# A token tower with two attentions and eight experts: the first attention written out for all 64 sequences, its start and two handovers reordered

### Which function is being tuned?

```python
h = tok(x, ids_1003, ids_5, mask, tables, pe, combine_w, combine_b)   # weighted sum of 4 looked-up rows and pe
h = h + attn(layernorm(h), qkv_w, qkv_b, proj_w, proj_b)              # 12 heads of 64: 192 -> 3*768 -> 192
h = h + ffn(layernorm(h), ...)
# ffn(x): x = x + attention(layer_norm(x))                            # 12 heads of 16
#         xn = layer_norm(x); top 2 of 8 experts by xn @ gate_w
#         return x + sum over the 2 of gate * (gelu(xn @ w1[e] + b1[e]) @ w2[e] + b2[e])
```

### What was edited?

The number of turns that `pipeline` writes out ahead of the loop in the first attention goes from 2 to `n_seq - 10` beyond the farthest distance, on all four engines. At the start of the first attention the pair table is stored from ScalarE's queue, the first sequence's gathers take another order, one bias load takes the place of two, and most of VectorE's weight splits move into the first turns. In the second attention the rows of the last sequence but one are put into the queues after those of the last. In the experts the loads and splits of the experts' weights get other distances.

```diff
--- before.py
+++ after.py
@@ -283,7 +283,7 @@
 
     wq_src, wv_src = A["L0_attn_qkv_wT"][:, 0:QK], A["L0_attn_qkv_wT"][:, QK:QK + CH * P]
     SMALL = 16 * (7 + 2 * sizes[3] - 1)
-    WIDE = 16 * 8
+    WIDE = 16 * 7
     block = nc.Block()
     with block:
 
@@ -302,15 +302,12 @@
                 if m > 0:
                     sp.dma_start(seg_rows[at:at + n_corr, :], tables[3][m, :].partition_broadcast(n_corr)).then_inc(loaded, 16)
             load_split(sp, wide_loaded, stage, wq_src, QK)
-            for r in (64, 96):
-                sp.dma_start(stage_bias[r:r + 1, :], A["L0_attn_qkv_b"][:, 0:QK]).then_inc(wide_loaded, 16)
+            sp.dma_start(stage_bias[64:97, :], A["L0_attn_qkv_b"][:, 0:QK].partition_broadcast(33)).then_inc(wide_loaded, 16)
             sp.dma_start(bias_out[:], A["L0_attn_proj_b"].partition_broadcast(P)).then_inc(wide_loaded, 16)
             sp.dma_start(bv_col[:], A["L0_attn_qkv_b"][0, QK:QK + CH * P].rearrange("(c p) -> p c", p=P),
                          allow_slow_non_contiguous=True).then_inc(wide_loaded, 16)
             sp.dma_start(stage_p[:], A["L0_attn_proj_wT"].rearrange("(c p) d -> p c d", p=P)).then_inc(wide_loaded, 16)
             load_split(sp, v_loaded, stage_v, wv_src, CH * P)
-            sp.wait_ge(cs_ready, 2)
-            sp.dma_start(cs_table, seg_rows[:]).then_inc(cs_stored, 16)
             given.load(nc, sp, A, route)
 
         @block.gpsimd
@@ -323,13 +320,15 @@
             pool.wait_ge(masks_ready, 3)
             nc.gpsimd.tensor_copy(ident16[:], ident[:]).then_inc(masks_ready, 1)
             pool.wait_ge(ids_ready, 3)
-            pool.wait_ge(cs_stored, 16)
 
             def gather(s, u):
                 waits_apart(pool, (masks_ready, 3), (first_added, s - 1), (embedded, s - 1), (base_added, s - 1))
                 nc.gpsimd.tensor_copy(ids_now[u][:], ids_all[:, 0:3, bass.ds(s, 1)].rearrange("p n o -> p (n o)")).then_inc(ids_at_hand, 1)
                 waits_apart(pool, (masks_ready, 3), (ids_at_hand, s + 1))
-                for n in (2, 0, 1):
+                start = isinstance(s, int) and s == 0
+                for n in (0, 1, 2) if start else (2, 0, 1):
+                    if start and n == 2:
+                        pool.wait_ge(cs_stored, 16)
                     nc.gpsimd.indirect_dma_start(
                         out=rows[n][u][:, :], out_offset=None, in_=sources[n],
                         in_offset=bass.IndirectOffsetOnAxis(ap=ids_now[u][:, n:n + 1].bitcast(U32), axis=0),
@@ -351,6 +350,8 @@
 
             def add_bias(s, u):
                 pool.wait_ge(y_ready, s + 1)
+                if isinstance(s, int) and s == 0:
+                    pool.wait_ge(split_step, 8)
                 nc.gpsimd.tensor_tensor(h_all[:, seq(s)], h_all[:, seq(s)], bias_out[:], ALU.add).then_inc(bias_added, 1)
 
             def turn(run):
@@ -360,7 +361,7 @@
                 run(copy_y, 1)
                 run(add_base, 0)
 
-            pipeline(pool, n_seq, turn, 2)
+            pipeline(pool, n_seq, turn, n_seq - 10)
 
 
         @block.scalar
@@ -368,15 +369,16 @@
             def to_hi(dst, src):
                 return nc.scalar.activation(dst, src, ACT.Copy, scale=W_SCALE)
 
+            act.wait_ge(cs_ready, 2)
+            act.dma_start(cs_table, seg_rows[:]).then_inc(cs_stored, 16)
             act.wait_ge(wide_loaded, WIDE)
             to_hi(w_qk.a_hi[:], stage[:, 0, :]).then_inc(weights_ready, 1)
             to_hi(w_qk.b_hi[:], stage[:, 1, :]).then_inc(weights_ready, 1)
-            to_hi(wp_hi[:], stage_p[:]).then_inc(weights_ready, 1)
-            to_hi(bqk_hi[64:65, :], stage_bias[64:65, :]).then_inc(weights_ready, 1)
-            to_hi(bqk_hi[96:97, :], stage_bias[96:97, :]).then_inc(weights_ready, 1)
+            to_hi(bqk_hi[64:97, :], stage_bias[64:97, :]).then_inc(weights_ready, 1)
             act.wait_ge(v_loaded, 48)
             to_hi(w_v.a_hi[:], stage_v[:, 0, :]).then_inc(weights_ready, 1)
             to_hi(w_v.b_hi[:], stage_v[:, 1, :]).then_inc(weights_ready, 1)
+            to_hi(wp_hi[:], stage_p[:]).then_inc(weights_ready, 1)
 
             def xt_high(s, u):
                 act.wait_ge(xt_filled, s + 1)
@@ -435,7 +437,7 @@
                 run(ot_high, 2, 0)
                 run(ot_high, 2, 1)
 
-            pipeline(act, n_seq, turn, 2)
+            pipeline(act, n_seq, turn, n_seq - 10)
 
 
         @block.vector
@@ -578,22 +580,32 @@
             nc.vector.tensor_copy(bv_wide[:], bv_col[:].unsqueeze(2).to_broadcast([P, CH, P])).then_inc(bv_widened, 1)
             dve.wait_ge(weights_ready, 1)
             to_lo(w_qk.a_lo[:], stage[:, 0, :], w_qk.a_hi[:]).then_inc(split_step, 1)
-            dve.wait_ge(weights_ready, 2)
-            to_lo(w_qk.b_lo[0:DB, :], stage[0:DB, 1, :], w_qk.b_hi[0:DB, :]).then_inc(split_step, 1)
-            dve.wait_ge(weights_ready, 5)
-            to_lo(wp_lo[:], stage_p[:], wp_hi[:]).then_inc(split_step, 1)
-            nc.vector.tensor_copy(w_qk.b_lo[64:65, :], bqk_hi[64:65, :]).then_inc(split_step, 1)
-            to_lo(w_qk.b_lo[96:97, :], stage_bias[96:97, :], bqk_hi[96:97, :]).then_inc(split_step, 1)
-
-
-            dve.wait_ge(bias_sum, 1)
-            nc.vector.tensor_tensor(bias_out[:], bank_o[0][:, 0:D], bias_out[:], ALU.add).then_inc(split_step, 1)
-            dve.wait_ge(weights_ready, 7)
-            to_lo(w_v.a_lo[:], stage_v[:, 0, :], w_v.a_hi[:]).then_inc(split_step, 1)
-            to_lo(w_v.b_lo[0:DB, :], stage_v[0:DB, 1, :], w_v.b_hi[0:DB, :]).then_inc(split_step, 1)
-            dve.wait_ge(split_step, 8)
             nc.vector.memset(stats[0][:], 0.0).then_inc(const_done, 1)
             dve.wait_ge(const_done, 1)
+
+            def lower_tail(s, u):
+                if not isinstance(s, int) or s > 0:
+                    return
+                dve.wait_ge(weights_ready, 2)
+                to_lo(w_qk.b_lo[0:DB, :], stage[0:DB, 1, :], w_qk.b_hi[0:DB, :]).then_inc(split_step, 1)
+
+            def bias_rows(s, u):
+                if not isinstance(s, int) or s > 0:
+                    return
+                dve.wait_ge(weights_ready, 3)
+                nc.vector.tensor_copy(w_qk.b_lo[64:65, :], bqk_hi[64:65, :]).then_inc(split_step, 1)
+                to_lo(w_qk.b_lo[96:97, :], stage_bias[96:97, :], bqk_hi[96:97, :]).then_inc(split_step, 1)
+
+            def later_weights(s, u):
+                if not isinstance(s, int) or s > 0:
+                    return
+                dve.wait_ge(weights_ready, 5)
+                to_lo(w_v.a_lo[:], stage_v[:, 0, :], w_v.a_hi[:]).then_inc(split_step, 1)
+                to_lo(w_v.b_lo[0:DB, :], stage_v[0:DB, 1, :], w_v.b_hi[0:DB, :]).then_inc(split_step, 1)
+                dve.wait_ge(weights_ready, 6)
+                to_lo(wp_lo[:], stage_p[:], wp_hi[:]).then_inc(split_step, 1)
+                dve.wait_ge(bias_sum, 1)
+                nc.vector.tensor_tensor(bias_out[:], bank_o[0][:, 0:D], bias_out[:], ALU.add).then_inc(split_step, 1)
 
             def turn(run):
                 run(ln_stats, 1)
@@ -608,15 +620,18 @@
                 run(ot_low, 5, 1)
                 run(minima, 3, 0)
                 run(xt_low, 2)
+                run(later_weights, 2)
                 run(ln_aggr, 1)
+                run(lower_tail, 1)
                 run(v_low, 3, 1)
                 run(minima, 3, 1)
                 run(ln_apply, 1)
+                run(bias_rows, 1)
                 run(add_output, 5)
                 run(embed, 0, 0)
                 run(embed, 0, 1)
 
-            pipeline(dve, n_seq, turn, 2)
+            pipeline(dve, n_seq, turn, n_seq - 10)
 
 
         @block.tensor
@@ -631,7 +646,7 @@
                 last = mm(bank_o[0][:, 0:D], bv_wide[:, c, :], stage_p[:, c, :], c == 0, c == CH - 1)
             last.then_inc(bias_sum, 1)
             pe.wait_ge(masks_ready, 3)
-            pe.wait_ge(const_done, 1)
+            pe.wait_ge(id_step, 16)
 
             def transpose_y(s, u):
                 pe.wait_ge(y_ready, s + 1)
@@ -643,6 +658,8 @@
             def project(s, u, j):
 
                 w = bank_w[j % 2]
+                if isinstance(s, int) and s == 0 and j in (0, 4):
+                    pe.wait_ge(split_step, 4 if j == 0 else 6)
                 if j == 0:
                     pe.wait_ge(xt_ready, 3 * s + 3)
                 elif j == 1:
@@ -707,6 +724,8 @@
 
             def project_out(t, u, j):
 
+                if isinstance(t, int) and t == 0 and j == 0:
+                    pe.wait_ge(split_step, 8)
                 pe.wait_ge(ot_lo_ready[j], t + 1)
                 dst = bank_o[0][:, 0:D]
                 for c in range(3 * j, 3 * j + 3):
@@ -735,7 +754,7 @@
                 run(weigh_values, 2, 0)
                 run(transpose_prob, 1, 0, 0)
 
-            pipeline(pe, n_seq, turn, 2)
+            pipeline(pe, n_seq, turn, n_seq - 10)
 
 
 class SecondWeights:
@@ -1036,6 +1055,13 @@
                 nc.gpsimd.tensor_copy(slot_now[w][:], slot_f[w][:]).then_inc(slot_now_ready, 1)
```

(13 more changed lines are left out.)

### What does the profiler show before the change?

One profiled execution on the slowest core, in us unless ns is written; L12 is line 12 of the kernel. 1 busy time (PEld: TensorE's weight loads), 2 busy tenths in 40 slices (PEclk: granted clock), 3 DMA queues, 4 the chain that ended last, 5 costly groups with the idle time before them and its releaser, 6 DMA issues. The chain is left out here.

```text
span 1899.8 us, 74589 instructions
## 1 busy us (share of the span) xinstructions
PE 1752.1 (92%) x24416; PEld 1577.0 (83%) x24417; DVE 1416.2 (75%) x4070; ACT 1443.3 (76%) x4100; POOL 1034.2 (54%) x1891
## 2 busy tenths in 40 slices
PE   2999999999999999799999999999389999999992
PEld 2899999999999999588888888887279999999992
DVE  5788888888888888679999989899585555555551
ACT  2777777777777777489999999999487777777771
POOL 4444444444444443137878788887625555555552
PEclk9999999999999999899999999999689999999996
DMA  5111111100111110411122111111354333434435
GB/s 118 31 25 25 26 27 28 25 25 25 25 25 28 28 25 13 86 43 57 53 74 70 35 41 39 37 41 39 81 124 64 61 61 59 61 59 60 60 59 150
DMA packets 89904, 95.44 MB, mean 50 GB/s; under 512 B 21142, under 2 KB 80772, under 8 KB 89639
## 3 DMA queue, kind: packets, MB, share of 16 engines
q0 software_dynamic: 35808, 45.77, 13.2%
q1 hardware_dynamic: 52775, 43.58, 8.8%
q10 hardware_dynamic: 1152, 3.95, 0.7%
HBM read 58.28 MB, written 41.28 MB: 52 GB/s over the span
## 5 line engine op out<-in xcount | busy, mean ns | idle before, releaser
L1905 POOL DMA_INDIRECT total<-y_out,dest x142 | 227.2, 1600 | 236.8 <-DVE y_out L2004 176.8
L1979 DVE TENSOR_TENSOR h_lo<-hf,h_hi 128x256 f16<-128x256 f32 x426 | 173.8, 422 | 156.8 <-ACT h_hi L1935 154.4
L2025 PE MATMUL banks<-c_xt,h_all 128*128 128x256 f16 x2130 | 280.8, 274 | 2.7 <-ACT c_xt L1929 2.1
L1941 ACT ACTIVATE hf<-banks,b 128x256 f32<-128x256 f32 x426 | 202.6, 476 | 98.7 <-DVE h_lo L1979 44.5
L404 ACT ACTIVATE prob<-banks,low 128x128 f32<-128x128 f32 x768 | 220.9, 383 | 35.7 <-DVE low L539 35.7
L2025 PEld LDWEIGHTS banks<-c_xt,h_all 128*128 x2130 | 204.6, 98 | 22.8 <-issue 3.5
L1128 ACT ACTIVATE u_prob<-banks,u_low 128x128 f32<-128x128 f32 x768 | 215.3, 417 | 4.1 <-DVE u_low L1290 4.0
L2025 PE MATMUL banks<-w_hi,h_hi 128*128 x852 | 210.0, 246 | 1.9 <-DVE y_sum L1996 0.7
L2025 PE MATMUL banks<-w_hi,h_lo 128*128 x852 | 209.7, 246 | 0.0
L2025 PE MATMUL banks<-w_lo,h_hi 128*128 x852 | 209.6, 246 | 0.0
L625 PE MATMUL banks<-xt_hi,w_qk_a_hi 128*128 128x128 f16 x768 | 169.1, 220 | 4.1 <-DVE xt_c L527 4.1
(11 more groups left out here) (327 smaller groups left out, 6738.3 us busy)
## 6 DMA issues: line engine op xcount, KB each, us to landing
u_stage<-x_queue SPq DMA_DIRECT2D x71, 197.0 KB
total<-h_all SPq DMA_DIRECT2D x64, 96.0 KB
raw_w<-in_L_ffn_w SPq DMA_DIRECT2D x8, 576.0 KB, 13.7
raw_w<-in_L_ffn_w SPq DMA_DIRECT2D x11, 384.0 KB, 11.7
raw_w<-in_L_ffn_w SPq DMA_DIRECT2D x22, 192.0 KB, 12.1
total<-y_out,dest POOLq DMA_INDIRECT x142, 3.5
x_queue<-u_rows,u_slot_now POOLq DMA_INDIRECT x128, 2.7
pair_rows<-cs_table,ids_now POOLq DMA_INDIRECT x64
```

The source lines that it names most:

```text
L1905: nc.gpsimd.indirect_dma_start(out=route.total, out_offset=bass.IndirectOffsetOnAxis(ap=dest[u][:, a:a + 1].bitcast(U32), axis=0), in_=y_o ...
L1941: nc.scalar.activation(hf[c][:], bank_h[(HC * u + c) % DEPTH][:, 0:TILE], ACT.Gelu, bias=mix.b1[:, bass.ds(expert[u] * HC + c, 1)], scale= ...
L1979: nc.vector.tensor_tensor(h_lo[c][:], hf[c][:], h_hi[c][:], ALU.subtract).then_inc(h_lo_ready, 1)
L2025: return nc.tensor.matmul(dst, lhsT, rhs, start=start, stop=stop, **k)
```

### How fast was the old version?

| | us |
|---|---|
| median of 3 runs | 1903.15 |
| lowest, highest | 1900.91, 1903.15 |
| profiled execution: its own time | 1901.87 |
| its span | 1899.8 |
| TensorE busy | 1752.1 (92%) |
| VectorE busy | 1416.2 (75%) |
| ScalarE busy | 1443.3 (76%) |
| GpSimd busy | 1034.2 (54%) |

### What happened to the run time?

About level: a run takes 0.24% more time than it did.

The changed kernel takes 1909.02 us (median of 20 runs, 1903.43 to 1914.79), the kernel before 1903.26 us (20 runs, 1900.91 to 1909.32): a ratio of 1.0024, 95% interval 1.0014 to 1.0033. It became slower by about a quarter of a per cent, where 1891 us were forecast.

A forecast was written before the change was run, and what follows sets the result against it. TensorE was taken to set the pace in the first attention, so writing out gains 0; the smaller edits give 1903 - 5 - 2 - 5 = 1891 us, range 1883 to 1900.

The forecast's parts named there:

- 5 at the start: Start of first attention: y some 7 us earlier, less 2.3 us of VectorE bias rows now in between; leaves 5 us.
- 2 at the last scatters: End of second attention: last sequence but one's scatter no longer precedes GpSimd's last count; table 3 us earlier, gain 1 to 2.
- 5 in the experts: Experts: third tile's rows requested some 5 us sooner, meeting less traffic, by splits and loads two or three turns later; 5 us.
- 0 for writing out: First attention: TensorE sets the pace, so writing out all turns removes only register and branch work off the path; 0 us.
- The rival named in the prediction: First attention: TensorE's code fetch falls behind 0.3 us in each of 58 turns, 17 us lost, ending at 1908; slower 0.06.
- I estimate y some 7 us earlier: Start of first attention: sequence 0's y, at 35.95 before, comes some 7 us earlier as GpSimd begins about 14.5 us.
- the wait for the stored table: Start of first attention: GpSimd waits until 20.72 us for the pair table; removing this lets it begin about 14.5 us.
- some of it: Experts: part of the earlier request's gain is given back when later experts' weights arrive just in time; 5 us remain.

### Why the prediction of 1891 us was wrong

The forecast took 12 us off the 1903 us of the kernel before: 5 at the start, 2 at the last scatters, 5 in the experts, and 0 for writing out. Measured are 1909 us, 18 more than forecast. None of the three gains came. The start lost 2.6 us by the trace in place of winning 5, which is the largest part of the miss; the other two terms, 7 us together, came to nothing that can be measured; and writing out, put at 0, lost 2.9 us at a place where the prediction did not look. The steps that failed are, in that order: a wait was priced as if nothing stood behind it, the splits put off were taken to cost little later on, and an edit was priced only where it changes code.

**The main cause of the slowdown: the experts' loop, whose body the change does not touch, takes 2.9 us longer once ScalarE's and VectorE's programs of the first attention are written out.** The prediction said that writing out "removes register and branch work that lies off the path: 0 us, either way". For the first attention that was nearly right: 60 sequences take 688.0 us, not 688.7. But 48 tiles of the experts take 322.3 us in place of 319.4. With the turns written out and nothing else changed the kernel took 1905.8 us (a ratio of 1.0020 to the kernel before, 1.0012 to 1.0029) and its 48 tiles 321.9 us; with ScalarE and VectorE alone written out 1906.05 us (1.0016, 1.0006 to 1.0026) and 323.6; with TensorE alone 1901.78 us (0.9994) and 319.4, with GpSimd alone 1903.86 (1.0004) and 319.8. Of the eleven kernels profiled, once each, all six with these two engines written out have the slow loop (321.9 to 323.6 us), all five without it the fast one (318.5 to 319.8). The step that failed here is to have put writing out at 0 and looked for the effect only where the code was changed.

How it comes about is seen in part. TensorE loads the number of each tile's expert into a register. Where such a load overlaps the transfers of GpSimd's scatters it takes up to 560 ns, against 303 ns undisturbed, and in the six slow kernels the loads of four tiles take 0.25 to 0.38 us more, about what those four tiles take more (0.22 to 0.36 us). What ties this to the longer programs is a finding without a test of its own: VectorE's jump back to the loop's head takes 300 ns (branch to next instruction) in all six slow kernels and 274 ns in all five fast ones. A loop body at another address, whose jump is 26 ns longer, would shift VectorE against the others and so choose the pattern; that is argued, not shown. The six are just the kernels with VectorE's program written out, so the jump may as well be a companion. ScalarE's jump takes 252 or 253 ns in ten kernels and 264 in one slow one, and ScalarE and VectorE were not written out one without the other. The same thought for TensorE's code was tested and fell: moving its loop by 104 or by 152 instructions neither cured nor caused the slow loop.

**The rival named in the prediction, TensorE's code falling behind in 58 turns and 17 us lost, did not occur.** Its 1908 us are near the 1909 measured, but that is chance. With TensorE alone written out the kernel took 1901.78 us, a ratio of 0.9994 (0.9984 to 1.0004), with 161 pieces of code fetched in place of 91. The Trainium skill ("Runtime: NRT & Kernel Launch", section "Instruction fetch mechanics") says that code is fetched ahead in blocks of 16 KiB at a cost that is mostly hidden: the trace agrees, 161 pieces in 2.64 MB. The same section gives branches as a reason for full unrolling, since a taken one can stall the fetch if its target is not among the two blocks held; in the kernel before no piece came for TensorE between 103 and 752 us, its loop of two turns turning inside what was there, and there was next to nothing for unrolling to win.

**The start was forecast 5 us faster and is 2.6 us slower at the fourth sequence.** "I estimate y some 7 us earlier": y, the first sequence's normalised rows, came 1.2 us earlier, at 34.74. GpSimd did start at 14.40, but the rows of the pair table, asked for at 18.30, were there only at 27.60, 8.08 us of them spent waiting for the transfer, among the weight loads that fill the DMA engines up to then (busy share 1.01 from 24 to 28 us). Before, the same gathers were asked for from 22.78 on, when the weight loads were nearly through (0.36 from 24 to 28 us), and used at 28.42 without a wait. The prediction priced the wait for the stored table and not the traffic that it had stood in front of. The change also added to this traffic: its one bias load brings 198 KB where the two had brought 12 KB. How much of the wait is due to that was not run. Then the splits moved behind the first embedding stand, 3.3 us of them, right ahead of the second sequence's statistics (43.20, not 39.23), and TensorE, busy for all of the stretch from 60 to 80 us before, is busy for 18.86 of the 20 us. With the old start under the other edits the 4th sequence came at 69.0 us in place of 72.4; in total that kernel took 1906.74 us (a ratio of 1.0022), which is not told apart from the changed kernel's 1.0024.

**The last scatters: forecast 2 us, nothing seen.** From the last sequence but one getting its slots to the first tile's copy it takes 18.4 to 20.1 us in the four kernels with the new order and 18.5 to 19.0 in the five with the old order (the two kernels that had waits added to TensorE right there are left out). The table of tiles is indeed made sooner after that point (the count of the last sequence follows 1.5 to 1.6 us later and not 3.8), but all four scatters then stand behind it, and the rows can't be read before all have landed. The old order under the other edits was not run.

**The experts: forecast 5 us, none.** The third tile's rows do come sooner, 12.2 us behind the first tile's copy and not 14.1. But a split that is put off lands in a full turn. ScalarE's splits in the chain of waits, after:

```profile
1400.32 0.91 ACT h_all L1700
1401.23 1.05 ACT w_hi L1701
...
1408.35 0.92 ACT h_all L1700
1409.28 1.05 ACT w_hi L1701
...
1416.40 0.92 ACT h_all L1700
1417.33 1.05 ACT w_hi L1701
```

They recur every 8.05 us: tiles that hold a split take 7.84 to 8.06 us, later ones about 6.65. Before, three tiles paid this, now five do, and at the 12th tile nothing is left (77.1 us from the first copy, 76.1 before). With the old distances under the other edits the kernel took 1908.39 us (a ratio of 1.0026 to the kernel before, where the changed kernel has 1.0024), no measurable difference. The prediction expected "some of it" to be given back; by the trace it was all.

Added up from the two profiled executions: 2.6 us for the start, 0.7 saved in the first attention, 2.9 in the experts' loop: 4.8 us. The ratio of 1.0024 stands for 4.6 us, the medians for 5.8. These two executions are 7.4 us apart, though. The other 2.6 us lie between the last sequence's copy and the first tile's (624.4 us, not 621.7), in the tiles up to the 12th (77.1 us, not 76.1) and behind the 60th (1.1 us less). Without the two kernels that had waits added there, the first of these stretches takes 622.0 to 624.4 us with the new order of the last scatters and 621.0 to 623.6 with the old; the second takes 74.6 to 78.5 over all eleven kernels. So for this part no cause is shown.

### What carries over to other kernels?

A loop whose engines are coupled by semaphores can have more than one steady pattern, some tenths of a per cent apart, and an edit far away in the program can choose between them: before judging a change of 0.2%, compare the period of the loops that it does not touch. A wait taken away at a start pays only if what it held back is not itself queued; look at when the transfer lands, not at when it is issued, and at how many bytes a merged load brings. And work moved out of a start into full turns was paid there: nothing of it was saved in these runs.

### What did the runs show that was not expected?

- Register loads on TensorE are 303 ns undisturbed and up to 560 ns while a scatter's packets move, and the loop grew by about as much as they did.
- Writing out 52 more turns on all four engines saved 0.7 us of 689 in the first attention; there too it came with ScalarE and VectorE (687.9 us), not with TensorE (688.7).
- 152 instructions that wait for a semaphore long reached are not free: TensorE took 16.5 us to pass them, 0.11 us each.
